# Two attention layers with feed-forwards: maxima inside the query tiles, values staged before the output weights' split, ScalarE casting the first expert, last transposes in another order

**Profiler page.** One profiled execution on the slowest core, in us unless ns is written; L12 is line 12 of the kernel. 1 busy time (PEld: TensorE's weight loads), 2 busy tenths in 40 slices (PEclk: granted clock), 3 DMA queues, 4 the chain that ended last, 5 costly groups with the idle time before them and its releaser, 6 DMA issues.

```text
span 1387.6 us, 18180 instructions
## 1 busy us (share of the span) xinstructions
PE 1289.6 (93%) x6986; PEld 555.8 (40%) x6986; DVE 840.5 (61%) x1450; ACT 446.8 (32%) x804; POOL 648.2 (47%) x272
## 2 busy tenths in 40 slices
PE   5798778999998879999999999999979999999998
PEld 3455545444443322222222322224534444444443
DVE  7983991143344447888888888824466954363622
ACT  3683011101110026666666666671212101010000
POOL 5005615350003336778778877883014653453510
PEclk9989787999999989999999999999999999999999
DMA  8382213020004210010000001000023442452401
GB/s 311 115 304 72 80 47 91 31 61 0 0 25 138 75 58 18 19 36 18 19 27 27 18 18 35 1 1 1 0 81 122 140 144 91 148 164 67 137 0 60
DMA packets 38621, 97.17 MB, mean 70 GB/s; under 512 B 6160, under 2 KB 16400, under 8 KB 38544
## 3 DMA queue, kind: packets, MB, share of 16 engines
q1 hardware_dynamic: 37392, 91.94, 20.8%
q10 hardware_dynamic: 1152, 4.19, 0.7%
HBM read 85.49 MB, written 10.49 MB: 69 GB/s over the span
## 4 chain that ended last, share of the span: by engine, by line
PE 78%; DVE 15%; issue 2%; POOL 2%; ACT 2%; DMA 1%; SPq 0%; ACTq 0%; POOLq 0%; DVEq 0%
PE bank L559 46%; PE bank L767 12%; PE bank L754 8%; PE bank L806 6%; DVE mxp L1346 3%; PE bank L574 2%; PE bank L578 2%; PE bank L634 1%; DVE xn L1187 1%; DVE R L1152 1%; POOL R L535 1%; DVE XTl L1246 1%; DVE xn L1336 1%; DVE lnv L1184 1%; DVE R L1493 1%
## 5 line engine op out<-in xcount | busy, mean ns | idle before, releaser
L1346 DVE TENSOR_REDUCE mxp<-bank 128x1 f32<-128x512 f32 x512 | 317.4, 679 | 62.2 <-PE bank L754 61.5
L535 POOL TENSOR_TENSOR R<-R 128x2048 f32<-128x2048 f32 x64 | 290.2, 4535 | 80.2 <-ACT R L1073 80.2
L1073 ACT ACTIVATE R<-bank 128x512 f32<-128x512 f32 x512 | 271.7, 603 | 147.3 <-PE bank L806 145.2
L559 PE MATMUL bank<-XTh,R 128*128 128x512 bf16 x896 | 274.1, 383 | 10.0 <-POOL R L547 8.3
L480 POOL TENSOR_TENSOR R<-stage_w,zero 128x1024 f32 x36 | 70.1, 1946 | 358.2 <-DMA stage_w<-wts_in 230.2
L559 PE MATMUL bank<-R 128*128 128x512 bf16 x960 | 209.3, 379 | 2.3 <-DVE R L1528 2.0
L559 PE MATMUL bank<-XTl,R 128*128 128x512 bf16 x448 | 171.8, 383 | 0.0
L547 POOL TENSOR_TENSOR R<-stage_w,R 128x1024 bf16<-128x1024 f32 x32 | 76.1, 2392 | 172.2 <-DVE R L1493 172.2
L754 PE MATMUL bank<-R 96*128 96x512 bf16 x352 | 131.7, 385 | 15.0 <-DVE mxp L1346 11.0
L767 PE MATMUL bank<-R,stage_c 128*32 128x512 f32 x1024 | 137.5, 609 | 5.9 <-POOL stage_c L511 5.7
L559 PEld LDWEIGHTS bank<-R 128*128 128x128 bf16 (+1 forms) x960 | 93.8, 98 | 116.0 <-DVE R L1528 2.5
(11 more groups left out here) (174 smaller groups left out, 1467.0 us busy)
## 6 DMA issues: line engine op xcount, KB each, us to landing
stage_w<-wts_in SPq DMA_DIRECT2D x36, 512.0 KB, 3.6
stage_w<-w_in SPq DMA_DIRECT2D x32, 512.0 KB, 3.5
stage_c<-w_in SPq DMA_DIRECT2D x32, 512.0 KB, 3.5
R<-q_scr SPq DMA_DIRECT2D x48, 128.0 KB, 2.4
XTh<-ctx_nat_in SPq DMA_DIRECT2D x11, 512.0 KB, 4.7
XTh<-ctx_t_in SPq DMA_DIRECT2D x9, 512.0 KB, 5.2
X<-x_in SPq DMA_DIRECT2D x8, 512.0 KB, 7.1
q_scr<-R SPq DMA_DIRECT2D x32, 128.0 KB, 1.8
```

The costliest lines, as they stand in the source:

```text
L535: pool.tensor_tensor(PS[j % 2], PB[2 * j % 4], PB[2 * j % 4 + 1], ALU.add).then_inc(p_add, 1)
L559: mm = pe.matmul(o, a, m, start=first and a is ah and bs is bh, stop=last and a is al)
L1073: act.activation(PB[kt % 4][:, h * S:(h + 1) * S], bank[t_bank(g, t)][:, :], ACT.Exp, scale=float(HD) ** -0.5).then_inc(exp_done, 1)
L1346: dve.tensor_reduce(mxp[head // REP % 2][:, m, n // 2, n % 2:n % 2 + 1], bank[s_bank(u)][:, :], AX.X, ALU.max).then_inc(s_max, 1)
```

**Starting point.**

- median of 3 runs: 1386.14 us
- the profiled execution, its own time: 1389.39 us
- span of its profile: 1387.6 us
- TensorE (PE) busy: 1289.6 us, 93%
- VectorE (DVE) busy: 840.5 us, 61%
- GpSimd (POOL) busy: 648.2 us, 47%
- ScalarE (ACT) busy: 446.8 us, 32%
- mean granted clock of TensorE: 0.971 of full speed
- one maximum over 512 keys (VectorE, line 1346), 512 of them: mean 679 ns
- one expert low part (GpSimd, line 547), from either half of the staging ring: mean 2392 and 2288 ns
- one addition of probability tiles (GpSimd, line 535): mean 4535 ns
- one output weight's high and low part (GpSimd, lines 480 and 482): mean 1946 and 2200 ns

**Reference program.**

```python
# x: 2 x 512 x 1024, ctx: 2 x 1024 x 1024
x = x + tanh(g_xattn[0]) * matmul(fake_quant(layernorm(x)), fake_quant(ctx))
x = x + tanh(g_ffn[0]) * (layernorm(x) @ W_org.T + lora_mixture(layernorm(x)))
# 32 query heads and 8 key/value heads of 32, 1024 keys, softmax
q, k, v = layernorm(x) @ Wq, ctx @ Wk, ctx @ Wv
x = x + tanh(g_xattn[1]) * (softmax(q @ k.T * 32 ** -0.5) @ v) @ Wo
# 3 experts; the first token of each batch element chooses 2 for the whole element
h = layernorm(x)
ratio = mean(abs(h[:, 153:])) / (mean(abs(h[:, :153])) + 1e-8)
gates = softmax(concat(h, ratio) @ gate_w + gate_b)
for i in range(2):
    j = top_idx[:, 0, i]
    moe += top_val[..., i] * (func[j](h @ w1[j] + b1[j]) @ w2[j] + b2[j])
x = x + tanh(g_ffn[1]) * moe
```

**Change tried.** The score steps of an item are no longer issued ahead of the item but within it, one ahead of each odd chunk of the contraction. GpSimd stages the values of groups 0 and 1 ahead of the split of the output weights. The 16 casts of the first expert's weights go from VectorE to ScalarE (`weights_hi`), with a semaphore of their own. The transposes of tiles 5, 6 and 7 are issued earlier: tile 5 ahead of output tile 7, tile 6 right behind it, tile 7 behind chunk 2 of the first expert layer.

```diff
@@ GpSimd
-            split_group("o", o_h, o_l)
...
+            stage_values(0)
+            stage_values(1)
+            split_group("o", o_h, o_l)
...
-            stage_values(0)
-            stage_values(1)
             for slot in range(4):
                 pool.wait_ge(q_out[slot], 16 * 2 * B * KT // 4)
...
-                pool.wait_ge(ew_hi, n - N_WT + 1)
+                if n < W1_N(1):
+                    pool.wait_ge(ew_act, n - N_WT + 1)
+                else:
+                    pool.wait_ge(ew_hi, n - W1_N(1) + 1)
@@ TensorE
-            def query_item(item):
+            def query_item(item, steps=()):
...
                 for k in range(KT):
+                    if k % 2 == 1:
+                        for n in steps[k // 2:k // 2 + 1]:
+                            if n % STEPS == 0:
+                                loaded(n // STEPS)
+                            score_step(n)
...
-                for n in scores_in(item):
-                    if n % STEPS == 0:
-                        loaded(n // STEPS)
-                    score_step(n)
                 if item == Q_TURN:
                     max_rows(0)
-                query_item(item)
+                query_item(item, scores_in(item))
...
             output_tile(TB + 2)
+            turn(TB + 1)
             output_tile(TB + 3)
-            turn(TB + 1)
+            turn(TB + 2)
...
-                if k == 1:
-                    turn(TT - 2)
-                if k == 4:
+                if k == 2:
                     turn(TT - 1)
@@ ScalarE
-            def normalise(n, t, par, sums):
+            def normalise(n, t, par, sums, before_turn=lambda: None):
...
+                before_turn()
                 act.wait_ge(turned, n + 1)
...
-            for t in range(TT):
+
+            def weights_hi(first, count):
+                for c in range(first, first + count):
+                    landed, n_landed = expert_in(N_WT + c)
+                    act.wait_ge(landed, n_landed)
+                    act.activation((w1_h, w2_h)[c // KT][:, ds(c % KT, D)], stage_e[c % RING_E][:, :],
+                                   ACT.Copy).then_inc(ew_act, 1)
+
+            for t in range(TT - 3):
                 normalise(2 * TT + t, t, t % 2, True)
+            act.wait_ge(pv_mm, KT * GROUPS)
+            act.wait_ge(p_add, KT // 2 * GROUPS)
+            for t, before, after in ((TT - 3, (0, 2), (2, 2)), (TT - 2, (4, 2), (6, 1)), (TT - 1, (7, 1), (8, 4))):
+                normalise(2 * TT + t, t, t % 2, True, lambda before=before: weights_hi(*before))
+                weights_hi(*after)
...
+                            if s == 0 and f == KT // 2 - 1:
+                                weights_hi(12, 4)
@@ VectorE
             output_norm(TB + 2, lambda: lo_parts(2 * TT + TB + 1, TB + 1))
-            dve.wait_ge(pv_mm, KT * GROUPS)
-            dve.wait_ge(p_add, KT // 2 * GROUPS)
-            for c in range(4):
-                weight_hi(W1_N(0) + c)
             output_norm(TB + 3, lambda: lo_parts(2 * TT + TB + 2, TB + 2))
-            for c in range(4, KT):
-                weight_hi(W1_N(0) + c)
             lo_parts(3 * TT - 1, TT - 1)
...
-                ahead = 6 if s == 0 else 2
-                for f in range(ahead):
-                    weight_hi(W1_N(s) + KT + f)
+                ahead = 2
+                if s > 0:
+                    for f in range(ahead):
+                        weight_hi(W1_N(s) + KT + f)
                 for f in range(KT):
-                    if f + ahead < KT:
+                    if s > 0 and f + ahead < KT:
                         weight_hi(W1_N(s) + KT + f + ahead)
```

More of the change, by code:

```diff
@@ L301, in build @@
         b2_in = sem("b2_in")
+        ew_act = sem("ew_act")
         ew_hi = sem("ew_hi")
```

**Predicted.** TensorE, busy 93% of the span, was taken to bound the kernel. Gains of 11 + 5.7 + 1.5 + 11 + 1 = 30 us off 1386, with 1.5 us given back, made 1357.5 us; 8 times in 10 between 1351 and 1367.

**Effect.** Run time went down by 2.8%.

The changed kernel takes 1348.39 us (median of 4 runs, 1345.48 to 1349.66), the kernel before in the same job 1386.52 us. The ratio is 0.9721 with a 95% interval from 0.9693 to 0.9749: 38 us less, between 35 and 43. The forecast, 1357.5 us, had the side right and the size too small; the measured time lies 2.6 us under the low end of the range.

What follows compares the result with a forecast made beforehand.

Steps and rivals of the forecast that it cites:

- the tail: Last stage: TensorE's waits of 8.3, 2.0 and 1.7 us and clock 0.92; 11 us of these 12 counted, 1 us for the clock.
- a wait was taken as worth its own length: Query tiles: TensorE waits 11.0 us, 8 times, for VectorE's maxima; with score products spread, all 11 us should go.
- the staged values: First group's weighting: the 5.7 us wait for staged values goes, with perhaps 1.5 us from the clock's dip to 0.85.
- GpSimd's additions: First group: GpSimd's first addition still stands behind the output weights' split, but has slack until step 16.
- The granted clock of 0.92 from 1030 to 1095 us: Last stage: TensorE runs at clock 0.92; removing the gaps was counted as 1 us for the clock.
- The reason given for the tail: Last stage: GpSimd waited for casts behind VectorE's statistics; idle ScalarE makes them earlier, and last transposes no longer wait for each other.
- Three guards: The 1.5 us given back for small new waits, and the two parts of the slower case of 1392 us.
- give-back of 1.5 us: Taken off the gain for small new waits: ScalarE waits for weights before copying tile 5's transposes, and routing follows sooner.
- slower case, 1392 us: ScalarE sits on late weights, queuing tiles 5 to 7; score products delay matmuls by weight loads: 1392 us; slower: chance 0.02.

**Why the prediction had the side right and the size too small.**

**The main cause of the gain** is that three stretches in which TensorE stood still, and the slow matmuls behind two of them, are gone, and no other engine opened a new one. Between the two traces the gain is 39.8 us: 13.0 for the score products between a query item's matmuls, 8.0 for the early staging of the values, 16.1 for the tail (order of the last transposes and ScalarE's casts together), and 2.7 us ahead of all of them. Undone one at a time, the three parts cost 13.0, 7.7 and 19.3 us in their traces; the last is 3.2 us more than the tail's gain, as the clock was low at more matmuls there. The forecast was 11, 7.2 and 12 us, less 1.5 us for new waits: 28.7 us.

**A step that failed: a wait was taken as worth its own length.** The prediction took 11.0 us of waits for maxima as 11 us of time. Together with 0.8 us at the first item (a wait for the first group's keys and queries, which it didn't count) they were worth 13.0 us: with only the score products put ahead of the items again, the stretch from the first score product to the attention groups went from 73.13 to 85.98 us at a wait of 11.0 us, as in the kernel before. A matmul of 512 columns has a record of 380 ns, but the next one starts 216 ns after it; idle time is counted from the record's end, so each of the eight gaps hides another 0.16 us of issue time, 1.3 us in all. (The Trainium skill, "TensorE: Matmul & The Clock Gate", sections "Single matmul latency" and "Back-to-back issue gap", gives (398 + N)/2.4 ns for one matmul and, as the isolated gap between two, N/2.4 + 2.5 ns, 379 and 216 ns at 512 columns; this case's trace agrees with both. For a stream of weight loads and matmuls in a real kernel the second section puts the spacing at about 131 ns; this trace has such a stream, and its spacing is 216 ns.) An item with four score products went from 7.58 to 6.06 us, 8 x 1.52 = 12.2 us.

**A step that was right: the staged values.** 5.7 us of wait and 1.5 us of clock were forecast, 8.0 us came. With the values late again the stage lost 7.7 us; with 26 matmuls in the gap, which held TensorE just as long, only 5.3 us (one run), and the eight matmuls behind it took 1.06 us in place of 1.93 us. So 2.4 us are paid for the clock alone, which was forecast as 1.5 us. That GpSimd's additions, which still stand behind the split, have slack was right too: they cost 0.4 us.

**The step that missed by most: the tail.** 12 us were forecast (11 of its 12.0 us of waits, 1 for the clock), 16.1 us came, in two parts. From the first output matmul to the fifth tile of the first expert's hidden layer (11.77 us): waits of 6.74, 1.66 and 1.56 us, three times 0.16 us hidden in the records, and six matmuls that took 2.5 us at the 1.2 GHz level where they take 1.3 us at full clock, 11.7 us in all. From there to the end (4.34 us): VectorE has the low parts of the hidden layer late for the second layer. The waits of 2.0 and 0.3 us there show this only in part. The rest, 1.7 us, went under nine matmuls behind the second batch element's gate logits that took 3.63 us where they take 1.95 us at full clock. These slow matmuls cost nothing of their own: with the casts put back on VectorE and no such dip, TensorE waited 2.0 and 2.0 us instead, and the stretch was 321.41 us, against 321.49 us in the kernel before. So this 1.7 us belongs to the change as well. The granted clock of 0.92 from 1030 to 1095 us, which the prediction read as one loss of 1 us, was these two stretches of slow matmuls: the first cost 1.2 us, the second hid 1.7 us of waiting. Why the clock fell behind the gate logits stays open. It fell there in the two traces that have both the old order and the casts on VectorE and in none of the six others; at the first batch element's gate logits it fell in one of the eight, where the edit can't reach.

**The reason given for the tail was only half the mechanism.** The prediction said that GpSimd waited for casts which stood behind VectorE's statistics, and counted on ScalarE to make them earlier; that the last transposes no longer wait for each other it named beside it, and did not tie it to the casts. What held VectorE was not its own work but 8.69 us of waiting for tile 5's transposes, issued behind output tile 7. With the casts put back on VectorE and the new order kept, only 0.4 us are lost up to the hidden layer's fifth tile, and 4.3 us at the second layer (4.65 us in all); with the old order and the casts on ScalarE, 9.9 us are lost. So the order of the transposes closes the large gap with either engine, and the casts' engine closes the wait at the second layer; ScalarE's casts without the new order trade the wait of 6.7 us for GpSimd against one of 7.3 us for VectorE's update of tile 7.

**Three guards that weren't needed.** No give-back of 1.5 us appeared; in the kernel after ScalarE waits 1.9 us for a weight to land, off the path. The forecast's slower case, 1392 us, had two parts. Score products between the matmuls of a tile did not delay them by their weight loads: six matmuls and one score product took 1.52 us, 216 ns each as without the score product. ScalarE sitting on late weights so that tiles 5 to 7 queue up did not come either, as the first four chunks had landed before their casts were due. It was no empty fear: with the old order, two casts ahead of a square root and slowed one-column operations put VectorE's update of tile 7 so late that TensorE waited 7.3 us.

The terms of the sum that were too small came to 8.4 us: 2.0 for the queries, 0.8 for the values, 4.1 for the tail and 1.5 for the give-back. That alone takes the forecast from 1357.5 to 1349.1 us, while the range, placed around the sum of idle times, left only 6.5 us for all that the sum didn't hold. With these terms the change is worth 37.1 us, and the timed ratio 0.9721 (0.9693 to 0.9749) says 38 us, between 35 and 43. The other 2.7 us between the two profiled executions are chance: the first score product starts at 419.76 us before the change and at 416.91 us after it, but in the runs made from the changed kernel, none of which touches what stands ahead of it by more than three matmuls, it starts anywhere from 415.40 to 419.28 us.

**What to carry to other kernels.**

Count the worth of a removed wait from the start times of the matmuls before and after it, not from the idle time alone: here each of the eight short gaps was worth 0.16 us more than its record, and a gap of 5.7 us or more another 1.2 to 2.4 us of slow matmuls behind it. Slow matmuls are not a loss by themselves: where the engine would have waited behind them anyway, as at the second layer here, they only take the place of the wait. When an in-order engine is late, look at what its queue was waiting for before moving its work elsewhere; here, against the run with both undone, the earlier transposes alone were worth 14.6 us and the 16 casts on ScalarE alone 9.4 us. Where two small parts of a change seem to close the same gap, each undone alone tells which closes which wait.

**What the runs showed of the hardware that was not expected.**

Some of VectorE's operations between SBUF tensors stretch while GpSimd subtracts weights. Next to GpSimd's low parts (2.3 us each) a cast of 128 x 1024 took 2.57 us, where it takes 0.65 us without them; the subtraction of the hidden layer took 2.49 us and 0.69 us; and a one-column product of two tensors took 1.85 us instead of 0.16 us, while a one-column operation with a single tensor input next to it took its usual 0.15 us. The Trainium skill, "SBUF — State Buffer", section "SBUF: two separate sides", says that VectorE and GpSimd share one pair of ports, which a GpSimd instruction, or one of VectorE with two SBUF inputs or in a mode that uses two ports, holds to its end; the trace agrees, as the stretched length is near that of one GpSimd instruction and the operation with one input isn't stretched. ScalarE's casts took 1.0 us each beside the same GpSimd work.

TensorE's clock fell to the 1.2 GHz level after idle stretches of 5.7, 5.9, 6.7 and 7.3 us, was still there when TensorE went on, which made every matmul behind the gap take twice as long for a while, and stayed at full speed through the same 5.8 us filled with matmuls. It also fell behind the 96 gate logits' matmuls of 3 columns, while TensorE was busy all the time by its records: in one of eight traces at the first batch element, in two of eight at the second. At the second layer it fell in one trace behind waits of 0.6 and 2.0 us, and stayed at full speed behind waits of 2.0 and 2.0 us in another.
